# Weighing attention values for two key tiles at once, with four slots of probabilities

## The chip, the cores and the metric

The kernel runs on one core of a Trainium2 chip. A core has five engines that run side by side and meet through semaphores: TensorE (PE; its weight loads are listed as PEld), VectorE (DVE), ScalarE (ACT), GpSimd (POOL) and SyncE (SP, which issues the DMAs here). The metric is the time of one execution in microseconds (us), the median of several runs; less is better. The TensorE clock that the chip grants is shown as a share of full speed, 1.00 being 2.4 GHz and 0.50 being 1.2 GHz.

## What is computed

Two transformer blocks follow one another on x of 4 batches, 512 tokens and 256 features. The first is a linear attention (the softmax stands on q and on k). The second, with which the change deals, is a full softmax attention of 16 heads of 16 features:

```python
q = (xn @ q_w + q_b).reshape(Bx, Tx, H, -1)
k = (xn @ k_w + k_b).reshape(Bx, Tx, H, -1)
att = jnp.einsum('bnhl,bmhl->bnmh', q, k)
att = att + (1.0 - mask) * -1000000.0
att = jax.nn.softmax(att, axis=2)
v = ((xn @ v_w + v_b) * src_mask[:, :, None]).reshape(Bx, Tx, H, -1)
y = jnp.einsum('bnmh,bmhl->bnhl', att, v).reshape(Bx, Tx, Dx)
e = jax.nn.silu(emb) @ emb_w + emb_b
scale, shift = jnp.split(e[:, None, :], 2, axis=2)
h = layer_norm(y, sb_norm_w, sb_norm_b) * (1.0 + scale) + shift
h = jax.nn.silu(h) @ out_w + out_b
return x + h
```

Each block begins with a layer norm of x. All of it is to hold to float32 accuracy, for which q and k are split into three bfloat16 parts that are stacked along the contraction.

## The kernel before

Tokens lie in tiles of 128 (NT = 4), heads in four groups of four (G = HG = 4). The second block works in **turns**. A turn has 16 **steps**, s = 0 to 15; step s stands for head group g = s // 4 and key tile m = s % 4. In one turn up to three batches are in flight: `att_b` is in its attention, `pre` (the next) is being prepared, `post` (the one before) is finished. There are five turns: turn(0, -, -), turn(1, 0, -), a loop of two turns with all three batches, turn(-, 3, 2), and `last_post`. Four of them have an attention; "the first attention turn" is turn(1, 0, -), "the loop turns" are the two of the loop, "the last attention turn" is turn(-, 3, 2).

In each step TensorE goes through four heads hh = 0 to 3 of the group:

- `scores` (line 1365): keys on the output partitions, queries on the 512 columns, bfloat16, into one of three PSUM banks taken in rotation. ScalarE takes the exponential of it into the tile `probs` (line 658).
- `maximum` (line 1336): a matmul of the same size the other way around, for a group that comes later, into one of two PSUM banks in rotation. VectorE reduces it to the row maxima (line 990), which go back into the stacked q as extra rows, so that the exponential needs no bias.
- `side`: half a piece of work for `pre` or `post` after hh = 2 of step s and the other half after hh = 0 of step s + 1: transposes of normalised rows (line 1184), projections to q and k (1191), to v and the output (1205). The tables `PRE_AT`, `XN_POST` and `OUT_AT` say which step has which; in the loop turns steps 1 to 12 have one, in the first attention turn steps 1 to 4, 7, 8, 11 and 12, in the last one steps 5, 6, 9 and 10.
- `weigh` (line 1381), after hh = 1: the probabilities of the step before, times the values v. For each head a float32 matmul of a 128x32 weight (16 values, a column of ones for the sum of the probabilities, zeros) over 512 columns, into its own 32 partitions of the bank OUTPUT. The four heads stand beside one another in the array. The trace shows two records for each of these matmuls, so eight for a `weigh`. Four key tiles add up in the bank, then ScalarE copies it (`take_o`, line 687), TensorE turns it (`turn_o`, 1395, at hh = 0 of steps 5, 9, 13 and of step 1 of the next turn) and VectorE divides by the sums (`normalise`, 1009 and 1010, in steps 5, 9, 13).
- `turn_max` (line 1349) right behind `weigh` in steps 2, 6, 10 and 14: four small transposes of the split maxima, which ScalarE copies into rows (`take_max_row`, 666).

Everything on an engine runs in the order in which it is written. VectorE also takes statistics and normalises in `between`: those of `pre` in steps 0 and 1 of a turn, one tile after each reduction, those of y of `post` in steps 3 and 4. ScalarE's other work (`read_side`, `mask_v`) stands between the exponentials.

Waits on the path: an M waits for the reduction of the M two before it (`a_read`), an S for the exponential of the S three before it (`probs_ready`). The exponential of step s waits until the `weigh` of step s - PROBS has been done (`probs_used`), since it writes the slot s % PROBS of `probs`. `mask_v` writes v of the next batch and waits for the `weigh` of steps 12 to 15 (`probs_used`). `probs` is also the room for three tiles of the first block.

Of the kernel before, what the change touches and what calls it, by code (L numbers as in the profile page):

```python
# [22 lines left out]
R_MAX = R_MASK + 3  # L23
K_MAX = R_MAX
K_EXP = R_MAX + 2
PROBS = 2

PLACES_Q = (slice(0, 3), slice(3, 5), slice(5, 6))
PLACES_K = (slice(1, 6, 2), slice(2, 5, 2), slice(0, 1))
# [31 lines left out]
def build(nc, a, out):  # L61
    with ExitStack() as ctx:
# [21 lines left out]
        w_v1 = sb("w_v1", [P, KT, D])  # L84
        probs = sb("probs", [P, PROBS, HG, T])
        cols = sb("cols", [P, N_COLS])
# [164 lines left out]
        STEPS = G * NT  # L251
# [287 lines left out]
        def _(act):  # L539
# [110 lines left out]
            def exponential(b, s, hh):  # L650
                u = HG * s + hh
                act.wait_ge(s_ps.sem, s_ps.at(b, u + 1))

                if s >= PROBS:
                    act.wait_ge(probs_used.sem, probs_used.at(b, s - PROBS + 1))
                elif not first(b):
# [451 lines left out]
        def _(pe):  # L1108
# [342 lines left out]
            def turn(pre, att_b, post, beside=lambda s: None):  # L1451
                for s in range(STEPS):
                    beside(s)
                    b, g, m = maxima_at(pre, att_b, s)
                    for hh in range(HG):
                        if att_b is not None:
                            scores(att_b, s, hh)
                        if b is not None:
                            maximum(b, g, m, hh)
                            if att_b is None:  # L1460
                                keep_warm(1, 2)
                            elif first(att_b) and s < 2:

                                keep_warm(1, TURNED)
                        if hh == 0:
                            side(pre, post, s - 1, 1)
                            if att_b is not None and s in (5, 9, 13):
                                turn_o(att_b, s // NT - 1)
                            if post is not None and s == 1:
                                turn_o(post, G - 1)  # L1470
                        if hh == 1:

                            if att_b is not None and s >= 1:
                                weigh(att_b, s - 1)
                            if post is not None and s == 0:
                                weigh(post, STEPS - 1)
                        if hh == 1:
                            row_b, row_g = rows_turned_at(pre, att_b, s)
                            if row_b is not None:
                                turn_max(row_b, row_g)  # L1480
                        if hh == 2:
                            side(pre, post, s, 0)

            def last_post():
                b = B - 1
                weigh(b, STEPS - 1)
                turn_o(b, G - 1)
                keep_warm(WARM_LAST_NORM, OUTPUT)
                for j in range(2):
                    for f in range(KT):  # L1490
                        for n in (2 * j, 2 * j + 1):
                            pe.wait_ge(tail["xn"], n + 1)
                            last = nc.tensor.transpose(ps[:, KT * j + f, (n % 2) * P:(n % 2 + 1) * P],
                                                       xn[1][:, n, f * P:(f + 1) * P], ident)
                        last.then_inc(tail["tp"], 1)
                keep_warm(WARM_LAST_TANH, OUTPUT)
                for j in range(2):
                    pe.wait_ge(tail["silu"], j + 1)
                    for n in (2 * j, 2 * j + 1):
                        last = tokens(ps[:, OUT_BANKS[j], (n % 2) * D:(n % 2 + 1) * D], tanh_h, w_out[1], n, D)  # L1500
                    last.then_inc(tail["out"], 1)
# [43 lines left out]
```

## Time and profile before

| | us |
|---|---|
| median of 3 runs | 446.41 |
| lowest and highest run | 444.62, 446.91 |
| span of the profiled execution | 445.0 |
| TensorE busy | 401.5 (90%) |
| VectorE busy | 330.9 (74%) |
| ScalarE busy | 243.0 (55%) |
| GpSimd busy | 89.8 (20%) |
| line 1381, the weighing: 512 records | 70.9 busy |

The span is that of one execution under the profiler and lies among the runs. The busy time of TensorE has modelled ends: a matmul of 512 bfloat16 columns is shown as 0.38 us long while the next one starts 0.22 us after it. So the start times of its rows tell more than their lengths, and a line's busy time counts overlapping rows once. The attention turns take most of the second half of the span, from about 166 to 430 us; the first block and the set-up lie ahead of them.

### The profile page before, as it was taken

The numbers are of one execution on the slowest core, as the hardware profiler recorded it, in microseconds if no ns is written. First come the engines' busy times: TensorE is split into PE (matmuls) and PEld (weight loads), VectorE is DVE, ScalarE is ACT, GpSimd is POOL, SyncE is SP. The second block draws the span as 40 slices with busy tenths as digits, with TensorE's granted clock in tenths as the row PEclk, the third lists the DMA queues.
The fourth block names the chain that finished last, engine by engine and source line by source line (L and its number), as shares of the span: only waits on it lengthen the run. The fifth ranks groups of instructions, "written<-read, shape, count | busy, mean of one in ns | idle before, by whom it ended". The sixth has DMA issues, their size and how long they took to land.

```text
span 445.0 us, 6566 instructions
## 1 busy us (share of the span) xinstructions
PE 401.5 (90%) x1971; PEld 184.4 (41%) x1971; DVE 330.9 (74%) x709; ACT 243.0 (55%) x432; POOL 89.8 (20%) x82
## 2 busy tenths in 40 slices
PE   8198998989985899999988999998999998989986
PEld 4045647474473523433522334542343542233334
DVE  4955897989746798676778877788887777888223
ACT  1014253431543116777665787666788657667742
POOL 2950313113035101043101125101024300000000
PEclk9789899999997999999998999999999999999999
DMA  8910000000056401036611026632024552000101
GB/s 244 380 66 2 0 25 0 24 1 1 1 177 178 145 24 50 2 119 192 193 46 28 1 74 184 195 100 74 1 71 135 179 162 73 1 1 1 49 0 47
DMA packets 25768, 36.08 MB, mean 81 GB/s; under 512 B 2120, under 2 KB 21000, under 8 KB 25744
## 3 DMA queue, kind: packets, MB, share of 16 engines
q1 hardware_dynamic: 25744, 35.79, 25.7%
q8 instruction: 12, 0.20, 0.2%
q14 instruction: 12, 0.10, 0.1%
HBM read 20.96 MB, written 14.69 MB: 80 GB/s over the span
## 4 chain that ended last, share of the span: by engine, by line
PE 62%; DVE 20%; issue 7%; ACT 6%; POOL 3%; DMA 1%; SPq 0%; DVEq 0%; ACTq 0%; POOLq 0%
PE ps L1381 12%; PE ps L1205 12%; PE ps L1365 9%; PE ps L1336 9%; DVE row_max L990 8%; PE ps L1191 4%; PE ps L1199 3%; DVE stats L802 2%; PE ps L1176 2%; PE ps L1251 2%; ACT probs L658 2%; POOL rstd L473 2%; PE ps L1395 1%; DVE xn_in L825 1%; DVE xn_mid L825 1%
## 5 line engine op out<-in xcount | busy, mean ns | idle before, releaser
L990 DVE TENSOR_REDUCE row_max<-ps 128x1 f32<-128x512 f32 x256 | 167.5, 686 | 45.0 <-PE ps L1336 44.2
L658 ACT ACTIVATE probs<-ps 128x512 f32<-128x512 f32 x256 | 142.3, 595 | 64.0 <-PE ps L1365 63.3
L1336 PE MATMUL ps<-k_stack,q_stack 99*128 99x512 bf16 x256 | 98.5, 385 | 7.5 <-DVE row_max L990 5.7
L1365 PE MATMUL ps<-q_stack,k_stack 101*128 101x512 bf16 x256 | 96.5, 383 | 5.0 <-ACT probs L658 5.0
L1381 PE MATMUL ps<-probs,v 128*32 128x512 f32 x512 | 70.9, 612 | 0.0
L1365 PEld LDWEIGHTS ps<-q_stack,k_stack 101*128 101x128 bf16 x256 | 24.5, 97 | 66.2 <-ACT probs L658 36.2
L1336 PEld LDWEIGHTS ps<-k_stack,q_stack 99*128 99x128 bf16 x256 | 25.0, 98 | 55.7 <-DVE row_max L990 38.3
L471 POOL TENSOR_TENSOR var_eps<-mean_var,eps_col 128x4 f32<-128x4 f32 x15 | 3.0, 199 | 193.3 <-DVE mean_var L809 193.3
L1205 PE MATMUL ps<-w_out,tanh_h 128*128 128x256 f32 x128 | 30.6, 380 | 0.2
L1114 PE MATMUL ps<-zeros 128*128 128x512 bf16 x87 | 27.7, 416 | 1.2 <-DVE zeros L749 1.2
L1205 PE MATMUL ps<-w_qv,xn_t 128*128 128x512 f32 x64 | 28.8, 592 | 0.0
L485 POOL TENSOR_TENSOR qk_rest<-qk,qk_part 128x1024 f32<-128x1024 f32 x8 | 17.1, 2136 | 57.0 <-ACT qk_part L571 57.0
L1205 PEld LDWEIGHTS ps<-w_out,tanh_h 128*128 128x128 f32 x128 | 24.1, 190 | 6.7 <-DVE tanh_h L835 1.8
L582 ACT ACTIVATE probs<-probs,k_negmax 128x512 f32<-128x512 f32 x8 | 5.8, 722 | 37.9 <-DVE k_negmax L868 37.9
L1199 PE MATMUL ps<-xn_t,w_k 128*128 128x512 f32 x32 | 16.9, 678 | 9.5 <-DVE w_qv L766 9.5
L488 POOL TENSOR_TENSOR qk_part<-qk_rest,qk_part 128x1024 bf16<-128x1024 f32 x8 | 17.0, 2128 | 41.4 <-ACT qk_part L575 41.4
L1381 PEld LDWEIGHTS ps<-probs,v 128*32 128x32 f32 x512 | 11.2, 108 | 22.5 <-issue 18.4
L547 ACT COPY xn_t<-ps 128x512 f32<-128x512 f32 x16 | 8.9, 581 | 21.1 <-PE ps L1176 20.6
L563 ACT ACTIVATE qk<-ps,bias_col 128x512 f32<-128x512 f32 x16 | 11.0, 687 | 16.8 <-PE ps L1191 16.8
L479 POOL TENSOR_TENSOR x<-x,vec 128x1024 f32<-128x1024 f32 (+1 forms) x8 | 18.9, 2363 | 0.0
L1205 PE MATMUL ps<-w_v,xn_t 128*128 128x256 f32 x64 | 17.5, 397 | 0.8 <-ACT qk L563 0.8
L666 ACT COPY max_row<-ps 8x512 bf16<-8x512 bf16 x16 | 8.9, 559 | 16.4 <-PE ps L1349 16.4
(135 smaller groups left out, 519.0 us busy)
## 6 DMA issues: line engine op xcount, KB each, us to landing
scratch<-qk_part SPq DMA_DIRECT2D x16, 384.0 KB, 3.2
q_stack<-scratch SPq DMA_DIRECT2D x16, 384.0 KB
k_stack<-scratch SPq DMA_DIRECT2D x16, 384.0 KB
scratch<-qk_part SPq DMA_DIRECT2D x16, 256.0 KB, 2.5
scratch<-qk_part SPq DMA_DIRECT2D x16, 128.0 KB, 1.8
x<-in_x SPq DMA_DIRECT2D x1, 1536.0 KB, 13.6
out<-x SPq DMA_DIRECT2D x3, 512.0 KB, 3.2
mask_wide<-in_mask_BxSx_fk SPq DMA_DIRECT2D x4, 256.0 KB, 3.2
```

The costliest lines, as they stand in the source:

```text
L479: nc.gpsimd.tensor_tensor(tokens_of(b), tokens_of(b), bias_out[:, layer:layer + 1, :].to_broadcast([P, NT, D]), ALU.add).then_inc(plus_rea ...
L485: nc.gpsimd.tensor_tensor(qk_rest[:, f, :, :], qk[:, f, :, :], qk_part[:, 0, f, :, :], ALU.subtract).then_inc(rest_ready.sem, 1)
L488: nc.gpsimd.tensor_tensor(qk_part[:, 2, f, :, :], qk_rest[:, f, :, :], qk_part[:, 1, f, :, :], ALU.subtract).then_inc(part2_ready.sem, 1)
L658: nc.scalar.activation(probs[:, s % PROBS, hh, :], ps[:, SCORES + u % 3, :], ACT.Exp).then_inc(probs_ready.sem, 1)
L990: nc.vector.tensor_reduce(row_max[:, g, n, m:m + 1], ps[:, MAXIMA + i % 2, :], AX.X, ALU.max).then_inc(a_read.sem, 1)
L1114: mm(ps[:, bank, :], zeros[:, 0:P], zeros[:, :], start=True, stop=True)
L1191: last = mm(ps[:, bank, :], wt[:, half, o * P:(o + 1) * P], xn_t[1][:, half, :], start=(half == 0), stop=(half == KT - 1))
L1199: last = mm(ps[:, bank, :], wt[:, f, o * P:(o + 1) * P], xn_t[0][:, f, :], start=(f == 0), stop=(f == KT - 1))
L1205: last = mm(out_cols, left[:, f, n * P:(n + 1) * P], wt[:, f, 0:width], start=(f == 0), stop=(f == KT - 1))
L1336: mm(ps[:, MAXIMA + i % 2, :], q_stack[0:K_MAX, h, n * P:(n + 1) * P], k_stack[0:K_MAX, h, :], start=True, stop=True).then_inc(a_ps.sem, 1)
L1365: mm(ps[:, SCORES + u % 3, :], k_stack[0:K_EXP, g * HG + hh, m * P:(m + 1) * P], q_stack[0:K_EXP, g * HG + hh, :], start=True, stop=True). ...
L1381: last = mm(ps[32 * hh:32 * hh + 32, OUTPUT, :], v1[:, m, g * HG + hh, :], probs[:, s % PROBS, hh, :], start=(m == 0), stop=(m == NT - 1))
```

## The change

`PROBS` goes from 2 to 4, and `weigh` is called for two steps at once. In even steps from 2 on, TensorE weighs steps s - 2 and s - 1 behind hh = 1; odd steps have none. In step 0 of a turn it weighs steps 14 and 15 of the batch before, and `last_post` does so for the last batch. The work in each `weigh` is the same, and so is the number of them.

```diff
-PROBS = 2
+PROBS = 4
...
                         if hh == 1:
 
-                            if att_b is not None and s >= 1:
+                            if att_b is not None and s >= 2 and s % 2 == 0:
+                                weigh(att_b, s - 2)
                                 weigh(att_b, s - 1)
                             if post is not None and s == 0:
+                                weigh(post, STEPS - 2)
                                 weigh(post, STEPS - 1)
...
             def last_post():
                 b = B - 1
+                weigh(b, STEPS - 2)
                 weigh(b, STEPS - 1)
                 turn_o(b, G - 1)
```

On TensorE, in the first attention turn, from `turn_o` (line 1395) at step 5 to `turn_max` (line 1349) at step 6; L1365 is `scores`, L1336 `maximum`, L1381 `weigh`. Before:

```order
L1395 MATMUL ps<-consts,o_sb 128x128 x4
L1365 MATMUL ps<-q_stack,k_stack 128x512
L1336 MATMUL ps<-k_stack,q_stack 128x512
L1381 MATMUL ps<-probs,v 32x512 x4
L1365 MATMUL ps<-q_stack,k_stack 128x512
L1336 MATMUL ps<-k_stack,q_stack 128x512
L1365 MATMUL ps<-q_stack,k_stack 128x512
L1336 MATMUL ps<-k_stack,q_stack 128x512
```

The same place in the changed kernel:

```order
L1395 MATMUL ps<-consts,o_sb 128x128 x4
L1365 MATMUL ps<-q_stack,k_stack 128x512
L1336 MATMUL ps<-k_stack,q_stack 128x512
L1365 MATMUL ps<-q_stack,k_stack 128x512
L1336 MATMUL ps<-k_stack,q_stack 128x512
L1365 MATMUL ps<-q_stack,k_stack 128x512
L1336 MATMUL ps<-k_stack,q_stack 128x512
L1365 MATMUL ps<-q_stack,k_stack 128x512
L1336 MATMUL ps<-k_stack,q_stack 128x512
L1365 MATMUL ps<-q_stack,k_stack 128x512
L1336 MATMUL ps<-k_stack,q_stack 128x512
L1381 MATMUL ps<-probs,v 32x512 x8
```

The `weigh` of step 5 has gone from between the second and the third pair of `scores` and `maximum`, and stands with the next one, four pairs further on.

On TensorE at the end of the last attention turn, steps 13 to 15 and `last_post`, where there is no `maximum` any more. Before:

```order
L1395 MATMUL ps<-consts,o_sb 128x128 x4
L1365 MATMUL ps<-q_stack,k_stack 128x512
L1381 MATMUL ps<-probs,v 32x512 x4
L1365 MATMUL ps<-q_stack,k_stack 128x512 x4
L1381 MATMUL ps<-probs,v 32x512 x4
L1365 MATMUL ps<-q_stack,k_stack 128x512 x4
L1381 MATMUL ps<-probs,v 32x512 x4
L1365 MATMUL ps<-q_stack,k_stack 128x512 x2
L1381 MATMUL ps<-probs,v 32x512 x4
L1395 MATMUL ps<-consts,o_sb 128x128 x4
```

The same stretch in the changed kernel:

```order
L1395 MATMUL ps<-consts,o_sb 128x128 x4
L1365 MATMUL ps<-q_stack,k_stack 128x512 x5
L1381 MATMUL ps<-probs,v 32x512 x8
L1365 MATMUL ps<-q_stack,k_stack 128x512 x6
L1381 MATMUL ps<-probs,v 32x512 x8
L1395 MATMUL ps<-consts,o_sb 128x128 x4
```

Four weighings in four places have become two and two, with five and six `scores` in a row ahead of them. The instructions of VectorE and of SyncE keep their order, and so do the computing ones of ScalarE.

## Rows read from the trace of the kernel before

**Rows 1.** The page: TensorE's share; groups: busy us, mean ns, idle before.

```profile
PE 401.5 (90%) x1971; PEld 184.4 (41%) x1971; DVE 330.9 (74%) x709; ACT 243.0 (55%) x432; POOL 89.8 (20%) x82
...
L990 DVE TENSOR_REDUCE row_max<-ps 128x1 f32<-128x512 f32 x256 | 167.5, 686 | 45.0 <-PE ps L1336 44.2
L658 ACT ACTIVATE probs<-ps 128x512 f32<-128x512 f32 x256 | 142.3, 595 | 64.0 <-PE ps L1365 63.3
```

**Rows 2.** Timeline of TensorE, steps 11, 13, 14: start, length, operation, wait.

```profile
284.07 1.06 PE L1381 MATMUL ps<-probs,v 128*32 128x512 f32 x8
285.07 0.39 PE L1365 MATMUL ps<-q_stack,k_stack 101*128 101x512 bf16 x1
...
288.65 1.06 PE L1381 MATMUL ps<-probs,v 128*32 128x512 f32 x8
...
293.66 1.07 PE L1381 MATMUL ps<-probs,v 128*32 128x512 f32 x8
...
294.88 0.38 PE L1336 MATMUL ps<-k_stack,q_stack 99*128 99x512 bf16 x1
...
296.05 0.39 PE L1336 MATMUL ps<-k_stack,q_stack 99*128 99x512 bf16 x1
...
296.65 0.39 PE L1336 MATMUL ps<-k_stack,q_stack 99*128 99x512 bf16 x1
296.97 1.06 PE L1381 MATMUL ps<-probs,v 128*32 128x512 f32 x8
```

**Rows 3.** Timeline of VectorE in step 13 of the first loop turn.

```profile
293.77 0.69 DVE L990 TENSOR_REDUCE row_max<-ps 128x1 f32<-128x512 f32 x1
294.37 0.25 DVE L1009 RECIPROCAL o_rec<-ps 128x16 f32<-128x16 f32 x1
...
295.30 1.29 DVE L990 TENSOR_REDUCE row_max<-ps 128x1 f32<-128x512 f32 x2 [0.22 <-PE ps L1336]
```

**Rows 4.** Timeline of TensorE in the set-up: eight narrow records twice in a row.

```profile
33.72 1.02 PE L1205 MATMUL ps<-w_qv,xn_t 128*128 128x512 f32 x2
34.67 1.06 PE L1139 MATMUL ps<-qk,cond_t 128*32 128x512 f32 x8
35.55 1.04 PE L1139 MATMUL ps<-qk_part,cond_t 128*32 128x512 f32 x8
36.52 0.70 PE L1128 MATMUL ps<-w_v,ln_b_wide 128*128 128x256 f32 x2
```

**Rows 5.** Timeline of VectorE, steps 0 and 1 of the second loop turn.

```profile
305.70 0.42 DVE L802 BATCH_NORM_STATS2 stats<-x 128x6 f32 x1
306.14 0.69 DVE L990 TENSOR_REDUCE row_max<-ps 128x1 f32<-128x512 f32 x1
...
310.05 0.74 DVE L825 TENSOR_SCALAR xn_in<-x,mean_var,rstd 128x256 f32 x2 [0.31 <-POOL rstd L473]
```

**Rows 6.** Timeline of TensorE, step 1 of the second loop turn.

```profile
310.52 0.65 PE L1184 MATMUL ps<-consts,xn_in 128*128 128x128 f32 x2 [0.77 <-DVE xn_in L825]
```

**Rows 7.** Timeline of ScalarE, step 7 of the first loop turn.

```profile
266.69 2.05 ACT L658 ACTIVATE probs<-ps 128x512 f32<-128x512 f32 x4
```

**Rows 8.** Timeline of TensorE: S0 of step 8, and S0 of the next turn.

```profile
267.43 0.38 PE L1365 MATMUL ps<-q_stack,k_stack 101*128 101x512 bf16 x1 [0.49 <-ACT probs L658]
...
303.53 0.39 PE L1365 MATMUL ps<-q_stack,k_stack 101*128 101x512 bf16 x1 [0.92 <-ACT probs L658]
```

**Rows 9.** Timeline of ScalarE, steps 14 and 15 of the first loop turn.

```profile
298.59 0.60 ACT L658 ACTIVATE probs<-ps 128x512 f32<-128x512 f32 x1 [1.30 <-PE ps L1365]
...
301.99 0.60 ACT L658 ACTIVATE probs<-ps 128x512 f32<-128x512 f32 x1 [0.50 <-PE ps L1365]
```

**Rows 10.** Timeline of ScalarE, step 14 of the last attention turn.

```profile
424.93 2.06 ACT L658 ACTIVATE probs<-ps 128x512 f32<-128x512 f32 x4 [0.48 <-PE ps L1365]
```

**Rows 11.** Windows, steps 1 and 2 of both loop turns: length, TensorE busy, clock.

```profile
236.72:247.13 10.41, 9.09 (x46) 0.84 0.00 0
308.15:316.98 8.83, 7.51 (x46) 1.00 0.00 0
```

## The prediction, made before the changed kernel ran

> **What bounds the kernel now.** I read the page first: TensorE is busy for 90% of the span, and the two engines that read its PSUM banks each have one large group [rows 1]. That says "TensorE bounds", but it is an average over steps of different kinds, so I read TensorE in order of time [rows 2] and laid VectorE beside it [rows 3]. In what follows S is a score matmul (line 1365), M a maxima matmul (1336), W one weighing (line 1381, eight records), the number behind it the head hh; "from W to W" is one step.
>
> Two kinds of step show. A step with side work is TensorE's own: from the W at 284.07 to the W at 288.65 are 4.58 us without a wait, and the work in it is eight S and M, two half projections and one W [rows 2]. In such a step VectorE and ScalarE wait for TensorE, so whatever TensorE saves is gained. A bare step (14, 15 and 0 in every turn, and others by turn) is different: from the W at 293.66 to the W at 296.97 are 3.31 us, while its eight S and M (0.22 each) and one W come to 2.85. The missing 0.46 is M0 and M1 waiting for a bank [rows 2]. The two maxima banks make this rule, which the rows give: a reduction starts 0.42 after its M (294.88 to 295.30) and the M after next may start 0.75 after that reduction's start (295.30 to 296.05); two reductions in a row take 1.29 where one takes 0.69, so they follow one another every 0.60 [rows 2, 3]. Checked on the bare step counted from its W: M2 1.22, its reduction 1.64, M0 2.39, M3's reduction 2.24, M1 2.99, W 3.31. The trace has 1.22, 1.64, 2.39, 2.99, 3.31. This rule is what I work out everything below with.
>
> **What a pair of weighings costs.** A W starts 0.32 after the M ahead of it instead of 0.22, and the next S starts 1.00 after the W starts [rows 2]: one W adds 1.10 to TensorE. Two in a row have not run in this loop, but the set-up has the same shape twice in a row, eight records each of 128x32 weights over 512 float32 columns: the second starts 0.88 after the first, and the next instruction on the full array 0.97 after that [rows 4]. So the second weighing of a pair adds 0.88 where it added 1.10 alone: about 0.21 saved for a pair where TensorE is the limit. There are 32 pairs (7 in the first attention turn, 8 in each of the other three, 1 at the end), so at most 32 x 0.21 = 6.7 us. Bounds of the second weighing: 0.85 (one float32 matmul of 512 columns on the full array: 33.72 to 34.67 less the 0.10 ahead of a W [rows 4]) to 1.10 (nothing saved); I take 0.88, the row of the same shape.
>
> The Trainium skill, "TensorEngine Tiling (Array Packing)", Key Properties, says that changing the tiling mode drains TensorE. The 0.10 ahead of a W and the 0.12 behind it agree with that [rows 2]; by this rule alone the sum would be the 6.7 us gained. The same page, Performance Considerations, says that tiling speeds up TensorE and not the evacuation of PSUM, which can then become the bottleneck. That speaks against this change.
>
> **What the longer block costs.** The block of 1.88 instead of 1.00 sits in front of S2 and M2 of every even step, and nothing is left in the odd step that hid VectorE's and ScalarE's other work. Per place, "before" and "after" counted from W to W of two steps, in which the saving of 0.21 is contained:
>
> 1. Odd step bare, VectorE normalising (steps 5, 9, 13 of the first attention turn, step 13 of both loop turns: five places). After M1 of the odd step VectorE does its reduction and the normalisation, and starts M2's reduction 1.53 after M1's, 0.22 of it idle and 0.08 the overlap of two operations in a row: 1.23 of work [rows 3]. Today W fills that time. Without it, from M1 = 0: M2 0.44, its reduction 0.42 + 1.23 = 1.65, M0 2.40, M3's reduction 2.25, M1 3.00, pair 3.31. Before: W 0.31, then 3.31, so 3.62. The pair saves 0.31 here and costs 0.88 at its front: **+0.57 each, +2.85 in all.**
> 2. Steps 0 and 1 of the two loop turns. VectorE takes the statistics of the next batch between the reductions of step 0 in program order; M2's reduction already starts the moment VectorE is free (306.14) and every step up to the normalised rows (310.05) and TensorE's transposes at 310.52, where it waits 0.77, hangs on it [rows 5, 6]. M2 of step 0 now comes 0.88 later and the whole chain with it. The W taken out of step 1 stood in front of that wait: nothing for it. **+0.88 each, +1.76.**
> 3. Steps 6 and 7 of the three turns with a "post" batch. ScalarE runs modulate, tanh and a cast in a row and gets to the exponentials of step 7 at 266.69; S0 of step 8 waits for the first of them and starts at 267.43 [rows 7, 8]. This chain starts from S2 of step 6, which comes 0.88 later, and the W taken out of step 7 only lengthens S0's wait. **+0.88 each, +2.64.**
> 4. Steps 14 and 15 of the three turns that prepare a next batch. ScalarE does the row copy and two maskings between exponentials, and S0 of the next turn waits for the last exponential (303.53) because both use bank 0 [rows 8]. ScalarE had 0.50 idle before the exponential of S2 of step 15 [rows 9]; counted from W of step 14, S0 was at 6.56, and now: exponential of S2 at 2.51, row copy, masking and three exponentials to 5.29, then 1.54 as before (301.99 to 303.53), 6.83. The masking's wait for weighing 12 ends with the pair and adds nothing, as it stands behind an exponential that comes later. **+0.27 each, +0.81.**
> 5. The 18 pairs left. By the same rule: first turn (steps 2, 6 and 10) -0.24 in all; each loop turn -0.39 (steps 2 +0.06, 4 +0.20, 8 -0.44, 10 -0.21; in 4 and 8 a wait of 0.4 for VectorE swallows half of the longer block); last attention turn +1.54 (steps 0 -0.07, 2 +0.63 since the statistics of y stand in bare step 3, 4 +0.02, 8 +0.25, 10 to 15 about +0.7). In that last stretch ScalarE sets the pace and idles 0.48 a step, until S2 behind each W [rows 10]; a longer block every second step costs it 0.3 more a pair. **-0.24 - 0.78 + 1.54 = +0.52.**
>
> Four slots of probabilities where there were two take away no wait: today an exponential asks for a weighing one step back that TensorE has issued long before, and the idle time of its group is all but 0.7 put down to S [rows 1]. Room for two more slots changes no instruction. The weighing moved at the end (14 goes behind S3 of step 15) runs while ScalarE works on the last exponentials; it is in term 5. Nothing moves on VectorE or SyncE's queue, and the DMAs wait for signals of S, not of W.
>
> **Sum:** 2.85 + 1.76 + 2.64 + 0.81 + 0.52 = **+8.6 us**, 445.0 to 453.6 for the profiled execution. The median of the runs is 446.4, 1.4 above that span, so I predict **455.0 us**.
>
> **Rivals.**
>
> A, faster: the waits are swallowed elsewhere and TensorE keeps what it saves, up to 6.7 us: 439.7 at best, some 442 with the waits of terms 2 and 3. For it: 90% busy, and 4.58-us steps without a wait. Against it: VectorE's chains in terms 2 and 3 are strictly in order and already tight. Chance 0.08.
>
> B, no change: TensorE's savings hold in all places of term 5 (18 x 0.21 = 3.8 gained) and the bare steps lose half of what I work out, with ScalarE's chain in term 3 partly hidden: -3.8 + 1.4 + 1.8 + 1.3 + 0.4 = +1.1, 447.5. This needs VectorE faster than its 0.60. Chance 0.10.
>
> C, slower still, by TensorE's clock. In the first loop turn steps 1 and 2 ran in 10.41 us, in the second in 8.83, with the same instructions and waits: in the first the granted clock was 0.84 over that stretch, after a step in which TensorE idled twice [rows 11]. A drop costs 1.6. The change makes TensorE idle 1.1 more ahead of those transposes and 1.1 more in step 7. From three more drops on this rival decides: 455.0 + 3 x 1.6 = 459.8, with five 463. Chance 0.17. On the other side the one drop of now may not come: -1.6.
>
> The forecast itself (450 to 459, up to two more or one fewer drop, and the second weighing at 0.85 to 1.00, which is -1.0 to +3.7 over the 32 pairs; the far end of 1.10, +7.0, is left to C's side of the range) has 0.65. About 0.5% (2.2 us) is what a measurement here can tell from no change. Faster by more: 0.08. Within: 0.07. Slower: 0.85. The range for 8 in 10 is 448.5 to 461.
>
> **What the profile after would show.** Each step right: 16 records of line 1381 in a row, the second eight 0.88 after the first, and the next S 1.00 after that. Term 1: M0 of step 6 held for a bank, the pair about 3.3 after M1 of step 5, some 0.6 longer from pair to pair. Term 2: 0.9 us more from the pair of step 0 to that of step 2, with TensorE's wait for the normalised rows near 2. Term 3: S0 of step 8 waiting some 1.7 for an exponential where it waits 0.5. Term 4: S0 of the next turn 6.8 after the pair of step 14, where 6.56 was. Granted clock under 1.0 in steps 1, 2 or 7 of the turns speaks for C. The sum is wrong if the second weighing takes much more or less than 0.88 (both add into the same bank here, unlike the row of the set-up), or if VectorE catches up within the side work of even steps faster than one reduction each 0.60.

## The result, and the profile after it

| | before | after |
|---|---|---|
| median (lowest to highest) of the runs side by side | 445.51 (442.48 to 446.91) | 459.65 (459.01 to 460.93) |
| span of the profiled execution | 445.0 | 457.1 |
| time of that same execution | 446.91 | 459.01 |

The changed kernel is slower: ratio 1.0309, 95% interval 1.0264 to 1.0354. The forecast was 455.0 with a range of 448.5 to 461.0. The direction is as forecast, the time lies near the range's upper end. Now and then an execution stands some 10 us below the others of its kernel (one of 19 of the kernel before, at 435.40, beside the first four experiments), so medians are compared.

The page of the changed kernel, the lines that answer to [rows 1], with the weighing's group:

```profile
PE 404.4 (88%) x1971; PEld 188.2 (41%) x1971; DVE 331.1 (72%) x709; ACT 240.1 (53%) x432; POOL 89.8 (20%) x82
...
L990 DVE TENSOR_REDUCE row_max<-ps 128x1 f32<-128x512 f32 x256 | 166.1, 684 | 56.7 <-PE ps L1336 55.9
L658 ACT ACTIVATE probs<-ps 128x512 f32<-128x512 f32 x256 | 139.6, 596 | 69.5 <-PE ps L1365 68.9
...
L1381 PE MATMUL ps<-probs,v 128*32 128x512 f32 x512 | 64.7, 623 | 0.0
```

The weighing got cheaper, as meant: 64.7 us busy where it was 70.9. Yet the two engines that read TensorE's banks wait more: the reductions' group idles 56.7 us ahead of its instructions where it was 45.0, and the exponentials' 69.5 where it was 64.0. TensorE is busy for a smaller share of a longer span.

Where the 12.1 us came from is told by the stretches between the same weighings. Windows of TensorE, before: from the W of step 2 of the first attention turn to the W of step 0 of the next turn; loop turn 1, its steps 0 to 3 and the rest; loop turn 2 the same; the last turn up to the last `turn_o`. Columns: length, TensorE busy, granted clock (the last two are of the DMAs).

```profile
176.29:233.07 56.78, 54.80 (x289) 1.00 0.34 105
233.07:251.69 18.62, 17.16 (x85) 0.91 0.10 26
251.69:304.50 52.81, 50.63 (x269) 1.00 0.40 123
304.50:321.54 17.04, 15.59 (x85) 1.00 0.10 29
321.54:374.43 52.89, 50.60 (x269) 1.00 0.39 122
374.43:430.33 55.90, 51.65 (x289) 1.00 0.06 18
```

The same stretches of the changed kernel:

```profile
176.21:234.81 58.60, 54.85 (x290) 1.00 0.33 104
234.81:255.31 20.50, 18.63 (x85) 0.83 0.07 19
255.31:309.52 54.21, 50.37 (x269) 1.00 0.39 122
309.52:330.21 20.69, 18.83 (x85) 0.84 0.07 18
330.21:384.50 54.29, 50.36 (x269) 1.00 0.39 121
384.50:442.45 57.95, 51.30 (x297) 1.00 0.05 16
```

| stretch | forecast | measured |
|---|---|---|
| first attention turn, from step 2 | +1.7 | +1.82 |
| loop turn 1, steps 0 to 3 | +0.94 on a turn without a clock drop (17.04): 17.98 | 20.50, where the old kernel took 18.62 |
| loop turn 2, steps 0 to 3 | +0.94: 17.98 | 20.69, where it took 17.04 |
| the rest of the two loop turns | +1.27 each | +1.40 each |
| last attention turn and its end | +2.4 | +2.05 |

Outside steps 0 to 3 of the loop turns the sum holds within 0.4 in every stretch. Inside them the changed kernel runs 2.5 and 2.7 us over the worked-out 17.98, at a granted clock of 0.83 and 0.84. Less the 1.58 that the kernel before lost in the same way in one of the two turns (18.62 against 17.04), that is 3.65 us, and the span missed its forecast by 3.5 (457.1 against 453.6).

The pair itself. Timeline of TensorE in the changed kernel, columns as in [rows 2]: a pair with the transposes of the maxima behind it, a pair with an S behind it, and the second eight records of the pair of step 0 in loop turn 1, whose first eight start at 234.81:

```profile
176.21 1.92 PE L1381 MATMUL ps<-probs,v 128*32 128x512 f32 x16
177.96 0.39 PE L1349 MATMUL ps<-ident_bf,max_part 128*8 128x128 bf16 x4
...
184.46 1.92 PE L1381 MATMUL ps<-probs,v 128*32 128x512 f32 x16
186.32 0.39 PE L1365 MATMUL ps<-q_stack,k_stack 101*128 101x512 bf16 x1
...
235.69 1.04 PE L1381 MATMUL ps<-probs,v 128*32 128x512 f32 x8
```

The second starts 0.88 after the first (234.81 to 235.69), the next S comes 1.86 after the pair's start (184.46 to 186.32), where 1.88 was worked out. So TensorE saves what it was said to save, and the loss is all in waits and in the clock.

### The profile page after: what moved, and what is told of

It is laid out like the page before. It is cut to its first block, busy times and chain, and to the rows that moved or that the text cites. A ratio compares the mean times of both kernels' runs of the same rounds, so it can differ in the third digit from the quotient of the medians.

```text
span 457.1 us, 6570 instructions
## 1 busy us (share of the span) xinstructions
PE 404.4 (88%) x1971; PEld 188.2 (41%) x1971; DVE 331.1 (72%) x709; ACT 240.1 (53%) x432; POOL 89.8 (20%) x82
## 4 chain that ended last, share of the span: by engine, by line
PE 61%; DVE 20%; ACT 7%; issue 7%; POOL 2%; DMA 1%; SPq 1%; ACTq 0%; DVEq 0%
PE ps L1381 13%; PE ps L1205 11%; PE ps L1336 8%; PE ps L1365 8%; DVE row_max L990 8%; PE ps L1191 5%; PE ps L1199 3%; ACT probs L658 3%; PE ps L1176 2%; DVE stats L802 2%; PE ps L1251 2%; DVE xn_mid L825 1%; DVE w_qv L766 1%; PE ps L1261 1%; PE ps L1184 1%
## 5 line engine op out<-in xcount | busy, mean ns | idle before, releaser
L990 DVE TENSOR_REDUCE row_max<-ps 128x1 f32<-128x512 f32 x256 | 166.1, 684 | 56.7 <-PE ps L1336 55.9
L658 ACT ACTIVATE probs<-ps 128x512 f32<-128x512 f32 x256 | 139.6, 596 | 69.5 <-PE ps L1365 68.9
L1336 PE MATMUL ps<-k_stack,q_stack 99*128 99x512 bf16 x256 | 99.8, 390 | 11.8 <-DVE row_max L990 9.1
L1365 PE MATMUL ps<-q_stack,k_stack 101*128 101x512 bf16 x256 | 98.0, 388 | 9.9 <-ACT probs L658 8.5
L1381 PE MATMUL ps<-probs,v 128*32 128x512 f32 x512 | 64.7, 623 | 0.0
L1336 PEld LDWEIGHTS ps<-k_stack,q_stack 99*128 99x128 bf16 x256 | 25.3, 99 | 69.6 <-DVE row_max L990 52.1
L1365 PEld LDWEIGHTS ps<-q_stack,k_stack 101*128 101x128 bf16 x256 | 25.0, 98 | 49.1 <-issue 17.5
L1381 PEld LDWEIGHTS ps<-probs,v 128*32 128x32 f32 x512 | 13.9, 112 | 32.9 <-issue 29.1
L687 ACT COPY o_sb<-ps 128x512 f32<-128x512 f32 x16 | 9.3, 584 | 17.1 <-PE ps L1381 17.1
```

Of the source, the lines that this page charges most:

```text
L658: nc.scalar.activation(probs[:, s % PROBS, hh, :], ps[:, SCORES + u % 3, :], ACT.Exp).then_inc(probs_ready.sem, 1)
L990: nc.vector.tensor_reduce(row_max[:, g, n, m:m + 1], ps[:, MAXIMA + i % 2, :], AX.X, ALU.max).then_inc(a_read.sem, 1)
L1336: mm(ps[:, MAXIMA + i % 2, :], q_stack[0:K_MAX, h, n * P:(n + 1) * P], k_stack[0:K_MAX, h, :], start=True, stop=True).then_inc(a_ps.sem, 1)
L1365: mm(ps[:, SCORES + u % 3, :], k_stack[0:K_EXP, g * HG + hh, m * P:(m + 1) * P], q_stack[0:K_EXP, g * HG + hh, :], start=True, stop=True). ...
L1381: last = mm(ps[32 * hh:32 * hh + 32, OUTPUT, :], v1[:, m, g * HG + hh, :], probs[:, s % PROBS, hh, :], start=(m == 0), stop=(m == NT - 1))
```

## The experiments

All were run beside the kernel before on the same chip; its median there was 446.83 in the first four, 446.80 in the next four and 447.18 in the last three. The changed kernel itself was not timed again, so a difference from its 459.65 goes across these groups of runs. The reading of the trace gave this theory: TensorE saves 0.21 a pair, the longer block starves the in-order chains of VectorE and ScalarE (terms 1 to 4), and the longer waits in step 1 of the loop turns draw a drop of TensorE's clock in both turns. Rivals: the four slots cost something of themselves; a pair costs something in TensorE whatever waits for it; the excess in steps 0 to 3 is a chain and not the clock.

**1. The slots alone.**

```diff
-PROBS = 2
+PROBS = 4
```

> The kernel before with four slots of probabilities and every weighing where it was: one half of the change alone. Theory 1 (the long block of two weighings starves VectorE and ScalarE, the slots have no part in it): as before, within 0.5% of it. Rival (the slots themselves cost or save something, by another place in memory or by exponentials that no longer wait): a part of the 14 us that the change cost shows up here, 450 us or more.

Measured: 446.87 (10 runs) against 446.83 (19 runs). The slots cost and bring nothing that these runs can tell; all that follows is the weighings' place.

**2. Something for TensorE to do in step 1.** The changed kernel with matmuls of zeros into a bank that is free there, ahead of the waits of step 1 of the loop turns; they add work and compute nothing. Four stand behind hh = 1, three ahead of the side work behind hh = 2.

```diff
+if s == 1 and pre is not None and post is not None:
+    pe.wait_ge(v_sum_ready.sem, v_sum_ready.at(pre - 1, 2))
+    keep_warm(4, SIDE)
...
+if s == 1 and pre is not None and post is not None:
+    keep_warm(3, SIDE)
```

> The changed kernel with seven matmuls of zeros (512 columns, 0.22 us each) in step 1 of the two loop turns, four where the weighing of step 0 used to stand and three ahead of the transposes that wait for the normalised rows; they write a bank that is free there. Theory 2 (the 3.6 us by which the forecast of the profiled execution was short is TensorE's clock, which falls to 0.5 in both loop turns because TensorE idles in step 1): the granted clock stays at 1.00 from step 1 to 3 of both turns, these stretches of steps 0 to 3 go from 20.5 and 20.7 us to about 18, the whole to about 454.5 us. Rival (the stretch is long because VectorE's chain is, and the clock only goes with it): no shorter, 459 to 460 us, and longer if the zeros stand in the way.

Measured: 455.24 (450.48 to 456.47), 4.4 less than the changed kernel's 459.65, with the more instructions. Windows of TensorE in this kernel: steps 0 to 3 of both loop turns, then two microseconds around the start of the second:

```profile
235.35:253.36 18.01, 16.98 (x91) 1.00 0.09 24
307.57:327.22 19.65, 18.62 (x93) 0.93 0.07 19
...
307.00:309.00 2.00, 2.00 (x11) 0.50 0.95 274
```

In the first loop turn the drop is gone and the four steps take 18.01 where 17.98 was worked out: term 2 is right in size (17.04 + 0.94), and the 2.5 us above it were the clock. In the second, the clock had fallen already at the turn's change, where TensorE waits for the last exponentials, so this turn takes 19.65, 1.6 above 18.01. The zeros in step 1 stand too late for that one, and the part of the expectation that put both turns at 1.00 failed.

**3. Single weighings in steps 0 to 4 and 15, pairs elsewhere.**

```diff
-if att_b is not None and s >= 2 and s % 2 == 0:
+if att_b is not None and (1 <= s <= 4 or s == 15):
+    weigh(att_b, s - 1)
+if att_b is not None and s >= 6 and s % 2 == 0:
     weigh(att_b, s - 2)
     weigh(att_b, s - 1)
 if post is not None and s == 0:
-    weigh(post, STEPS - 2)
     weigh(post, STEPS - 1)
...
 b = B - 1
-weigh(b, STEPS - 2)
 weigh(b, STEPS - 1)
```

> The changed kernel with single weighings behind steps 0 to 3 and for steps 14 and 15 as before the change, in step 1, 2, 3, 4, 15 and 0; pairs only in steps 6 to 14 (5 of them in each turn). Theory 1 and 2: steps 0 to 3 of the loop turns are as before, 17.0 us each, or 18.6 with a clock drop, and the pairs that are left cost some 5 us over the kernel before by the same rule (steps 6 and 7 of three turns 0.9 each, the bare odd steps 0.57 each, less what is saved beside side work): 450 to 451 us. Rival (each pair costs about the same wherever it stands, 14.1 us over 32 pairs): 20 pairs left cost 8.8, 454.3 us.

Measured: 451.52 (443.04 to 451.93; three of the four runs within 0.6, one far below). Windows of TensorE, steps 0 to 3 of loop turn 1 (loop turn 2 takes 17.05, at the full clock too):

```profile
233.90:250.94 17.04, 15.59 (x85) 1.00 0.12 30
```

Term 2 and both drops are gone together: 17.04 and 17.05 are the old kernel's undisturbed length. By the medians some 8 of the 14 us hung on these four steps and the turn's change, and the pairs of steps 6 to 14 still cost 4.7. In the traces, from the W of step 2 of the first attention turn to the last W, this kernel takes 256.4 where the kernel before takes 251.3, 5.1 more, although a clock drop of 1.6 that the kernel before has is missing here: without it these pairs cost 6.7, more than the some 5 that were worked out.

**4. Feeding VectorE earlier, in the kernel before.** If a bare step is VectorE's, M2 ahead of S2 right behind the W should shorten it.

```diff
+if hh == 2 and att_b is not None and b is not None:
+    maximum(b, g, m, hh)
 if att_b is not None:
     scores(att_b, s, hh)
-if b is not None:
+if b is not None and not (hh == 2 and att_b is not None):
     maximum(b, g, m, hh)
```

> The kernel before with one swap: at hh = 2, behind the weighing, the maxima matmul goes ahead of the score matmul. Theory 1 (in bare steps the end of the wait is set by how early VectorE gets the first maxima after the weighing): each bare step 0.22 us shorter, in 17 of them 3.7 us, given back where ScalarE sets the pace (0.22 each in about six places): about 443 us. Rival (bare steps are TensorE's own work, waits for a bank are an artefact of the profile): 445 to 446 us, or slower where ScalarE gets its scores later.

Measured: 446.71 (10 runs), ratio 1.000 (0.998 to 1.002). A miss. Windows of TensorE in this kernel: step 5 of the first attention turn, and step 0 of loop turn 1:

```profile
188.08:191.23 3.15, 3.14 (x18) 1.00 0.37 121
231.51:235.37 3.86, 3.66 (x21) 1.00 0.40 103
```

The bare step did fall, from 3.31 to 3.15, as the rule of reductions has it. But the same exchange puts S2 later: step 0 rose from 3.65 to 3.86 and the turn's change from 4.02 to 4.62, where ScalarE's exponentials are what is waited for. The gain was real and was given back in other steps. The clock moved as well: in this trace it stays at 1.00 in steps 0 to 3 of both loop turns, and falls once in the last turn (between 390 and 394 us).

**5. and 6. A faster VectorE, in both kernels.** The reduction reads 256 of its 512 columns, so half of the maxima's input is left out.

```diff
-nc.vector.tensor_reduce(row_max[:, g, n, m:m + 1], ps[:, MAXIMA + i % 2, :], AX.X, ALU.max
+nc.vector.tensor_reduce(row_max[:, g, n, m:m + 1], ps[:, MAXIMA + i % 2, 0:T // 2], AX.X, ALU.max
```

> The kernel before with every reduction of the maxima over 256 of its 512 columns (the maxima are then those of half the keys; that part of the computation is cut). Theory 1: a reduction takes some 0.35 us instead of 0.69, the wait for a bank in bare steps goes (2.85 us a step instead of 3.31), the statistics chain of steps 0 and 1 shortens: about 434 us. It is the base for the next one. Rival (the maxima banks don't bound any step): 445 us or more.

> The changed kernel with the same cut of the maxima to half the keys. Theory 1 (what the pairs cost at steps 5, 9, 13 and their like is VectorE's pace over two maxima banks): that part goes and TensorE's 0.21 us a pair comes through there; what stays are the chains of ScalarE (steps 6 and 7, 14 and 15), the start of step 0 and clock drops. So 1 to 7 us above half_before, 435 to 441 us, where it is 12 to 14 with whole reductions; the step pair 4 and 5 of the first attention turn, 0.55 us longer than before the change with whole reductions, is 0.2 shorter here than in half_before. Rival (a pair of weighings costs by itself, about 0.4 us each): still 12 to 14 us above half_before.

Measured: 432.82 (432.04 to 434.10) and 444.91 (443.13 to 445.36). The first is as expected, the second is above all that was: the kernels stay 12.1 apart where 14.1 was. Steps 4 and 5 of the first attention turn, expected 0.2 shorter than in the first kernel, are longer: 8.49 (179.61 to 188.10) where it has 7.96. So VectorE's pace is not the only thing that the longer block starves. A part of the 12.1 is the clock: in the traces the first kernel holds 1.00 through all its attention turns, the second falls to 0.50 three times for 3.4 us, twice at a turn's change (from 298.0 and 369.7) and once in the last turn. What stands in its place, in steps 5 and 6 of the first attention turn of the changed kernel with halved reductions, ScalarE's timeline:

```profile
184.70 0.69 ACT L563 ACTIVATE qk<-ps,bias_col 128x512 f32<-128x512 f32 x1 [0.43 <-PE ps L1191]
185.47 1.04 ACT L571 CAST qk_part<-qk 128x1024 bf16<-128x1024 f32 x1
186.43 2.54 ACT L658 ACTIVATE probs<-ps 128x512 f32<-128x512 f32 x5
```

and TensorE's:

```profile
187.07 0.39 PE L1365 MATMUL ps<-q_stack,k_stack 101*128 101x512 bf16 x1 [0.62 <-ACT probs L658]
```

Behind the projection that ends in step 5, ScalarE copies it (0.69), casts it (1.04) and only then gets to the exponentials; S0 of step 6 waits for the first of these. In the kernel before, W of step 5 filled that time. The changed kernel at full size shows both holders at the same place, TensorE's timeline, steps 5 and 6 of the first attention turn; then step 13; then S0 of step 8 in loop turn 1:

```profile
191.93 0.39 PE L1365 MATMUL ps<-q_stack,k_stack 101*128 101x512 bf16 x1 [0.36 <-ACT probs L658]
192.49 0.38 PE L1336 MATMUL ps<-k_stack,q_stack 99*128 99x512 bf16 x1 [0.17 <-DVE row_max L990]
...
226.22 0.38 PE L1336 MATMUL ps<-k_stack,q_stack 99*128 99x512 bf16 x1 [0.70 <-DVE row_max L990]
...
272.05 0.38 PE L1365 MATMUL ps<-q_stack,k_stack 101*128 101x512 bf16 x1 [1.05 <-ACT probs L658]
```

In steps 5 and 9 two chains come due together, VectorE's and ScalarE's, and in step 13 VectorE's alone; there the halved reductions take away half of the loss (8.25 for steps 12 and 13 where 7.97 was, at full size 8.87 where 8.32 was).

**7. Shortening ScalarE's chain of term 3.** The changed kernel with the cast of the second part taken from step 6 to step 7 of the table (ScalarE gets to it a step later, so the expectation speaks of steps 7 and 8).

```diff
-SECOND_PART = {6: 0, 10: 1}
+SECOND_PART = {7: 0, 10: 1}
```

> The changed kernel with ScalarE's cast of the second part of q and k (second_part, 1.03 us) in step 8 instead of step 7. Theory 1 for steps 6 and 7 (S0 of step 8 waits for ScalarE's row of modulate, tanh and cast ahead of the exponentials): S0's wait of 1.05 us in both loop turns goes to 0.1, these two stretches from 9.65 to about 8.7 us, the whole 1.9 us less, 457 to 458 us. Rival (the stretch is bound by VectorE or TensorE and S0's wait is swallowed): 9.6 us as they are, 459.7 us.

Measured: 470.15 (462.38 to 475.62), 10.5 above the changed kernel. A large miss in the sum, though the place itself did what was said: from the pair of step 6 to that of step 8, 8.70 us in loop turn 1 (270.25 to 278.95) where the changed kernel has 9.65 (264.22 to 273.87). GpSimd's timeline in this kernel:

```profile
280.32 2.13 POOL L488 TENSOR_TENSOR qk_part<-qk_rest,qk_part 128x1024 bf16<-128x1024 f32 x1 [9.86 <-ACT qk_part L575]
```

The same instruction starts at 271.49 in the changed kernel, behind a wait of 7.05. Counted from the pair of step 6, that is 10.07 here (from 270.25) and 7.27 there (from 264.22).

TensorE's timeline, step 9 of loop turn 1 of the kernel with the later cast:

```profile
289.98 0.39 PE L1336 MATMUL ps<-k_stack,q_stack 99*128 99x512 bf16 x1 [1.94 <-DMA k_stack<-mask_scratch]
```

So GpSimd's part of the splitting comes 2.8 us later in the turn, the DMAs that load the stacked k follow it, and an M waits 1.94 for them, a wait that neither of the two kernels has. Steps 8 and 9 take 13.16 us in this turn (278.95 to 292.11) where they took 9.56; in the first attention turn and in loop turn 2 they take 12.46 and 12.75 where they took 8.85 and 9.56. These three places make 10.4 us. The trace is that of the slowest of the four executions (475.62), and its clock stood at the low level for 20 us more than the changed kernel's, within these places and outside of them, so the rest of its length is not shown to be the cast's. The cast had been costed by what waits on ScalarE; whoever waits for its result had been forgotten.

**8. The two edits that had shown a gain, on the kernel before.** M2 ahead of S2 only in the bare steps where it paid, and three matmuls of zeros in step 1 of the loop turns.

```diff
+ahead = (hh == 2 and att_b is not None and b is not None and 1 <= s <= 14
+         and (pre is None or piece(pre, s)[0] is None)
+         and (post is None or s not in XN_POST + OUT_AT)
+         and (pre is not None or s in (1, 3)))
+if ahead:
+    maximum(b, g, m, hh)
 scores(att_b, s, hh)
-maximum(b, g, m, hh)
+if not ahead:
+    maximum(b, g, m, hh)
...
+if s == 1 and pre is not None and post is not None:
+    pe.wait_ge(v_sum_ready.sem, v_sum_ready.at(pre - 1, 2))
+    keep_warm(3, SIDE)
```

> The kernel before with single weighings, the maxima matmul ahead of the score matmul behind the weighing in the steps where the swap shortened the step (bare steps 5, 6, 9, 10, 13, 14 of the first attention turn, 13 and 14 of the loop turns, 1 and 3 of the last), and three matmuls of zeros ahead of the wait for the normalised rows in step 1 of the loop turns. Theory 1 and 2: 0.16 us in 12 steps, and no clock drop in step 1 (1.6 us where there was one): 443 to 444 us, against 446.8 for the kernel before on the same chip. Rival (what is won in the bare steps is lost in the wait for ScalarE at the turn's end, as in max_first): 446 to 447 us.

Measured: 445.03 (443.22 to 447.02, 6 runs) against 446.80 (11 runs): 0.4% less, which lies within what the runs scatter. In the trace the bare steps are 3.14 us long where they were 3.31, but each change of turn is 0.38 longer (4.40 for 4.02), as the rival had it. No version here is shown to beat the kernel before.

**9. and 10. Both readers fast.** In both kernels the reductions and, from step 4 of the first attention turn on, the exponentials too read 256 of 512 columns, so half of the maxima's input and half of the probabilities are left out. (These kernels have one more line: their L1366 is `scores`, L1337 `maximum`, L1382 `weigh`.)

```diff
-nc.scalar.activation(probs[:, s % PROBS, hh, :], ps[:, SCORES + u % 3, :], ACT.Exp
+w = T if first(b) and s < 4 else T // 2
+nc.scalar.activation(probs[:, s % PROBS, hh, 0:w], ps[:, SCORES + u % 3, 0:w], ACT.Exp
```

> The kernel before, with VectorE's reductions over 256 of the 512 columns and the exponentials from step 4 of the first attention turn on over 256 as well: half of the maxima and of the probabilities is left out, in both kernels of this pair alike. With the reductions alone halved the kernel before took 432.8 and the changed one 444.9, 12.1 apart, and ScalarE's chains stood where VectorE's had stood. This run is the base of the pair: 424 to 431.

> The same two cuts in the changed kernel. Theory (a pair saves TensorE 0.21, and its cost is only that the longer block starves the in-order chains of VectorE and ScalarE): with both engines fast the cost shrinks, and this run lies between 4 below and 4 above its base; the pairs of weighings of the first attention turn stand no further apart than the two steps did in the base, and what is left is step 1 of the loop turns, where the chain of the normalised rows and TensorE's clock stay. Rival (the pair costs by itself, in TensorE's array or its clock, whatever the other engines do): it stays 8 or more above its base, and the first attention turn is longer in this run as well.

Measured: 428.25 (425.75 to 429.77) and 431.98 (431.65 to 434.68): 3.7 apart. The distance goes 14.1, 12.1, 3.7 as first one and then both readers are made fast. The rival, a cost of 8 or more by the pair itself, falls. Windows of TensorE in the kernel before with both cuts: first attention turn from step 2, loop turn 1, loop turn 2, last turn up to its last weighing:

```profile
170.62:224.88 54.26, 53.62 (x290) 1.00 0.35 107
224.88:291.45 66.57, 65.11 (x354) 1.00 0.34 105
291.45:358.10 66.65, 65.10 (x354) 1.00 0.34 104
358.10:406.88 48.78, 47.66 (x281) 1.00 0.08 25
```

The same in the changed kernel with both cuts:

```profile
173.85:229.50 55.65, 52.74 (x290) 1.00 0.35 105
229.50:298.78 69.28, 65.61 (x354) 0.98 0.34 101
298.78:366.84 68.06, 64.19 (x354) 1.00 0.34 102
366.84:415.50 48.66, 46.20 (x282) 1.00 0.08 24
```

The last turn, which lost 1.9 up to the same weighing at full size (384.50 to 439.58 against 374.43 to 427.58), now loses nothing. TensorE's busy time is lower by 0.9 in the first attention turn and in loop turn 2, and by 1.5 in the last: the saving is there. In these two executions the four stretches of the changed kernel are 5.4 us longer together, 1.3 of it by a clock drop in loop turn 1 that the other lacks. One part of the expectation failed, that the first attention turn would be no longer: it is, by 1.39 (1.82 at full size). TensorE's timeline of the changed kernel with both cuts: S0 of step 6 of the first attention turn; the transposes of step 1 and S0 of step 8 in loop turn 1:

```profile
189.35 0.39 PE L1366 MATMUL ps<-q_stack,k_stack 101*128 101x512 bf16 x1 [0.42 <-ACT probs L659]
...
235.84 0.65 PE L1185 MATMUL ps<-consts,xn_in 128*128 128x128 f32 x2 [1.19 <-DVE xn_in L826]
...
263.17 0.38 PE L1366 MATMUL ps<-q_stack,k_stack 101*128 101x512 bf16 x1 [0.83 <-ACT probs L659]
```

The copy of 0.69 and the cast of 1.04 are as long as ever and still hold S0 of step 6; the chain of the normalised rows still holds step 1, and that of modulate, tanh and cast step 8. Most of what is left of the loss sits there: in loop turn 2, which loses 1.41, steps 0 and 1 lose 0.86 and steps 6 and 7 another 0.86, while steps 8 and 9 gain 0.64. In the first attention turn steps 4 and 5, 8 and 9, 12 and 13 lose 0.27 or 0.28 each.

**11. One pair only,** in step 10 of the two loop turns, where the sum had a gain.

```diff
-PROBS = 2
+PROBS = 4
...
+one = pre is not None and post is not None
+if one and s == 10:
+    weigh(att_b, 8)
-if att_b is not None and s >= 1:
+if att_b is not None and s >= 1 and not (one and s == 9):
     weigh(att_b, s - 1)
```

> The kernel before with four slots of probabilities and one pair alone: in step 10 of the two loop turns the weighings of steps 8 and 9 stand together, everything else is as before. From W of step 8 to W of step 12 the kernel before takes 19.40 and the changed one 19.03 (9.56 and 9.47). By the theory of saved TensorE time this place gains by the pair, with 8.7 from W of step 8 to the pair of step 10 (9.56 less the 0.88 of a second weighing at its front) and 9.5 to 10.6 from there to step 12: 18.2 to 19.3, so 0.1 to 1.2 less in each of two turns and 0.2 to 2.4 in all, about 445.5 in time, too little to be told in the median. By the rival (a pair costs wherever it stands) it is 19.6 or more.

Measured: 446.60 (445.32 to 447.43), ratio 0.9995 (0.9964 to 1.0025). Windows of TensorE from W of step 8 to W of step 12 in loop turn 1 (loop turn 2 takes 19.38):

```profile
268.25:287.64 19.39, 19.03 (x102) 1.00 0.59 180
```

Neither theory: the kernel before has 19.40 there, so the pair brings nothing and costs nothing. TensorE's timeline of this kernel, S0 and M0 of step 10, the step with the pair:

```profile
275.37 0.38 PE L1365 MATMUL ps<-q_stack,k_stack 101*128 101x512 bf16 x1
275.80 0.39 PE L1336 MATMUL ps<-k_stack,q_stack 99*128 99x512 bf16 x1
```

M0 starts 0.43 after S0, where the kernel before has them 0.22 apart: 0.21, just what the pair saves. Even in a step of 4.57 us without a visible wait, the W was the slack by which VectorE kept up.

## Why the prediction was right or wrong

**The price of a pair** (0.88 for the second weighing, 0.21 saved): right, 0.88 and 1.86 in the trace. The Trainium skill, "TensorEngine Tiling (Array Packing)", Performance Considerations, was weighed in the prediction for its remark that tiling does not speed up the evacuation of PSUM. With both evacuating engines made faster the loss fell from 14.1 to 3.7, which is in line with it, although here it is the place of the tiled matmuls that changed and not their speed.

**Term 1**, bare steps with a normalisation, +0.57 each: right in size. Steps 4 and 5, 8 and 9, 12 and 13 of the first attention turn take 8.86, 8.85 and 8.87 where 8.31, 8.31 and 8.32 were, +0.55. Its reason was only half of it: the prediction had VectorE as the sole holder, and in two of the three places ScalarE's copy and cast come due at the same time and take over when VectorE is made faster (experiment 6).

**Term 2**, +0.88 in steps 0 and 1 of the loop turns: right, as experiment 2 shows with the clock out of the way (18.01 against 17.98). TensorE's waits there, timeline of the changed kernel in step 1 of loop turn 1, answering to [rows 6]:

```profile
240.37 0.39 PE L1336 MATMUL ps<-k_stack,q_stack 99*128 99x512 bf16 x1 [0.77 <-DVE row_max L990]
...
241.69 0.80 PE L1184 MATMUL ps<-consts,xn_in 128*128 128x128 f32 x2 [0.93 <-DVE xn_in L825]
```

One wait "near 2" was forecast; it is two, 0.77 and 0.93, of the same chain on VectorE.

**Term 3**, +0.88 in steps 6 and 7 of three turns: right. Both loop turns 9.65 where 8.80 and 8.79 were, last turn 7.84 where 6.99 was. The wait of S0 of step 8 was to be 1.7 and is 1.05; the rest lies in short gaps ahead of it, such as 0.29 ahead of the projection of step 7.

**Term 4**, S0 of the next turn 6.8 after the pair of step 14: right, 301.76 to 308.55 is 6.79.

**Term 5**: +0.52 forecast for 18 pairs. Most places are near their numbers (of the last turn, steps 2 and 3 take 7.74 where 7.77 was worked out, steps 4 and 5 take 8.62 where 8.64 was). Three are not: steps 10 and 11 of both loop turns, 9.47 where 9.15 was worked out; the three pairs of the first turn, 0.05 gained where 0.24 was; and steps 10 to 15 of the last turn, +0.32 where about +0.7 was. They partly cancel, by luck, and term 5 comes to some +0.8.

**The step that failed** is rival C, the clock: "A drop costs 1.6", and "from three more drops on this rival decides". In the profiled execution there was one more drop than before, two instead of one, which the forecast's own case allowed for. But a drop was not worth 1.6. Windows of TensorE around the drop in the kernel before:

```profile
241.00:242.00 1.00, 0.72 (x3) 0.85 0.00 0
242.00:245.00 3.00, 3.00 (x15) 0.50 0.00 0
245.00:246.00 1.00, 1.00 (x7) 0.94 0.00 0
```

and around the first of the two in the changed kernel:

```profile
241.00:242.00 1.00, 0.32 (x1) 0.83 0.00 0
242.00:248.00 6.00, 5.96 (x22) 0.50 0.00 0
248.00:249.00 1.00, 1.00 (x12) 0.76 0.00 0
```

Before, the low level (0.50, 1.2 GHz) lasted 3.4 us: 0.30 of the first slice, 3.0, and 0.12 of the last. Now it lasts 6.8 (0.34 + 6.0 + 0.48), and as long in loop turn 2, from 316.7 to 323.6. So a drop cost 2.5 and 2.7. The price of a drop had been read from the one in the old trace's attention turns, as if every drop were of that length; the same trace has a low stretch of 6.8 us in the first block (139.3 to 146.1).

Neither the count nor the length of the drops is fixed by the order of the matmuls. The kernel of experiment 1, ordered as the kernel before, has a drop in both loop turns; steps 0 to 3 of the second:

```profile
303.24:321.86 18.62, 17.17 (x86) 0.91 0.10 26
```

There and in the first loop turn it takes 18.62, as the kernel before does in its first alone. And the kernel of experiment 7, whose matmuls are ordered as the changed one's, has the same two waits in step 1 of loop turn 1 (0.77 and 0.93), but its low level lasted 3.4 us, and steps 0 to 3 took 19.01, 1.0 above 17.98. That the changed kernel is at the low level for longer does hold over its executions: the mean granted clock was 0.962 or 0.963 in all four, and 0.965 to 0.977 in 35 of the 37 executions of the kernel before beside the experiments. What makes one drop twice as long as another, and how much of the 3.65 us would come back in other executions, no run here tells.

**The offset.** The span was set 1.4 below the median; the time of an execution is 1.9 above its own span in both kernels (446.91 to 445.0, 459.01 to 457.1), and the median of the changed kernel lies 0.64 above its profiled execution. The miss of 4.65 is then 3.5 from the span, 0.5 from the offset and 0.64 from which execution was profiled.

**The range and the rivals.** A (TensorE keeps its savings) and B (the waits are swallowed) are out: every wait that the prediction named is in the trace. C's direction was right; its condition, a count of drops, was too narrow, since their length counts as well.

## What to carry to other kernels

Work of the busiest engine that stands between the inputs of two slower readers is also their slack: before grouping it, count from each block to the next what the in-order engines have to do in the gap that it leaves, cast and copy included, since it is the gap and not the busy share that sets the time. When a chain is moved on one engine, follow its result to the last reader, across GpSimd and the DMAs. When an edit lengthens TensorE's waits ahead of a stretch of dense work, put a range on what a drop of the clock costs (1.0 to 2.7 us in the stretches read here), not the one value that a trace shows.

## What the runs showed of the hardware

- The low level of TensorE's clock lasted 3.4 us once and 6.8 us twice in the same steps of the same loop, each time behind two waits of TensorE in a row or nearly so: 0.77 and 0.56 for the normalised rows in the kernel before, 0.77 for a bank and 0.93 for the normalised rows in the changed one. The kernel before has the same 0.77 and 0.56 in loop turn 2 and no drop there. With seven matmuls of zeros among these waits the drop was absent in loop turn 1, and its four steps took 18.01 us in place of 20.50, although the zeros are work added.
- The transposes of the maxima follow a weighing sooner than an S does: 0.88 after a single one (279.29 to 280.17 in the kernel before) and 1.75 after a pair (176.21 to 177.96), against 1.00 and 1.86 with an S.
